# Output products split by heads, the logits' shift by halves, and two shared up-projections ahead of each expert loop

### What does this kernel compute?

```python
x = x + attn_a(layernorm(x))
x = x + ffn(layernorm(x))
x = x + attn_b(layernorm(x))
x = x + ffn(layernorm(x))

# attn_a, the end of it
out = jnp.einsum('bhqk,bhkd->bhqd', attn, v)          # 16 heads of 128
out = out.transpose(0, 2, 1, 3).reshape(B, S, H * D)
out = out * jax.nn.sigmoid(gate)
return out @ w_o.T                                    # sum over 16 heads

# ffn: 64 experts, top 4, capacity 32, hidden 64; 2 shared experts, hidden 256
logits = flat @ router_w.T
scores = jax.nn.softmax(logits, axis=-1)
_, topk_idx = jax.lax.top_k(logits + router_bias, K)
topk_w = jnp.take_along_axis(scores, topk_idx, axis=-1)
topk_w = topk_w / topk_w.sum(axis=-1, keepdims=True)
...
xg = flat[tok_table]
y = (silu(xg @ gate) * (xg @ up)) @ down              # by expert and slot
out = jnp.zeros_like(flat).at[tok_table.reshape(-1)].add((y * w_table[..., None]).reshape(-1, d))
out = out + sum_s (silu(flat @ sh_gate) * (flat @ sh_up)) @ sh_down
```

### What does the change do?

The output product of each tile is split in two: the first twelve heads (`project_early`, up to two steps sooner than the rest) and the last four (`project_late`, behind the values of its step). The shift of the logits by their maximum goes from one operation over eight tiles to two over four, the first before the second half's routing and the second behind the pairs' numbers, and the two exponentials follow all gates of the shared experts on ScalarE. In the second mixture block the first half's slot table stands before the turn of the second half. Two of the eight shared up-projections and their products with the gate stand ahead of each expert loop, in banks of their own.

```diff
@@ -46,7 +46,7 @@
 EG = P // CAP
 GROUPS = E // EG
 LOW = 15400
-ROUTE = 75
+ROUTE = 76
 FT = SF // P
 PAIRS = TOPK * N
 BUFFERS = 4
@@ -402,6 +402,8 @@
 
 
         LOGITS, POSITIONS, TABLE = (4, 2), (5, 0), (6, 7)
+        UPS_FIRST = 2
+        UP_BANK = ((5, 7, 0, 1, 2, 3, 0, 1), (5, 4, 0, 1, 2, 3, 0, 1))
         GATE_BANK = ((0, 3, 1, 2, 0, 3, 1, 2), (5, 6, 5, 6, 3, 5, 6, 3))
         GATE_AFTER = ((None,) * 4 + (0, 1, 2, 3), (None, None, 0, 1, None, 2, 3, 4))
 
@@ -821,14 +823,11 @@
                     silu_shared(1, 2)
                     silu_shared(1, 3)
                 xnT_copies(2 * l + 1, (2, 3))
-                for c in range(1 if l == 0 else 4, HIDDEN - 2):
+                for c in range(1 if l == 0 else 4, HIDDEN):
                     silu_shared(l, c)
-                act.wait_ge(shifted, l + 1)
                 for h in range(2):
-                    op = nc.scalar.activation(ex[:, h].rearrange("p e n -> p n e"), lg[:, h * ST:(h + 1) * ST], ACT.Exp)
-                op.then_inc(ex_done, 1)
-                for c in range(HIDDEN - 2, HIDDEN):
-                    silu_shared(l, c)
+                    act.wait_ge(shifted, 2 * l + h + 1)
+                    nc.scalar.activation(ex[:, h].rearrange("p e n -> p n e"), lg[:, h * ST:(h + 1) * ST], ACT.Exp).then_inc(ex_done, 1)
                 for it in range(GROUPS + 2):
                     if it < GROUPS:
                         g, u = it, l * GROUPS + it
@@ -1031,8 +1030,8 @@
                     dve.wait_ge(gate_done, k + 1)
                     dve.scalar_tensor_tensor(out=gated(k), in0=gated(k), scalar=1.0, in1=ps[:, 7, :], op0=ALU.add,
                                              op1=ALU.mult).then_inc(oT_done, 1)
-                if r >= LAST - ST + 1:
-                    add_output(r - (LAST - ST + 1))
+                if r >= LAST - ST:
+                    add_output(r - (LAST - ST))
                 if LAG <= r <= TILES:
                     turned()
                 if LAG <= r < TILES:
@@ -1097,12 +1096,13 @@
                                            pair_row[:, h, v].unsqueeze(1).broadcast_to([P, GROUPS, TOPK, ST]), ALU.mult))
                 link(dve.tensor_scalar(gmark[h][:, :, 3], gmark[h][:, :, 0], columns[:, 2:3], None, ALU.mult))
 
-            def shift(l):
-
-                bank = ps[:, LOGITS[l], :].rearrange("p (n e) -> p n e", e=E)
-                link(dve.tensor_reduce(rmax[:], bank, AX, ALU.max))
+            def shift(l, h):
+
+                at = slice(h * ST, (h + 1) * ST)
+                bank = ps[:, LOGITS[l], h * ST * E:(h + 1) * ST * E].rearrange("p (n e) -> p n e", e=E)
+                link(dve.tensor_reduce(rmax[:, at], bank, AX, ALU.max))
                 linked()
-                dve.tensor_tensor(lg[:], bank, rmax[:].unsqueeze(2).broadcast_to([P, NT, E]), ALU.subtract).then_inc(shifted, 1)
+                dve.tensor_tensor(lg[:, at], bank, rmax[:, at].unsqueeze(2).broadcast_to([P, ST, E]), ALU.subtract).then_inc(shifted, 1)
 
             def route_second(l, h):
 
@@ -1128,7 +1128,6 @@
                     dve.tensor_tensor(row_mark[h][:, j], iota_r[:], row[:, h, j:j + 1].broadcast_to([P, P, ST]),
                                       ALU.is_equal).then_inc(marked, 1)
 
-            add_output(ST - 1)
             add_output(ST)
             add_output(ST + 1)
             route_first(0, 0)
@@ -1244,8 +1243,8 @@
                 ln_apply(3, 1)
 
             def experts(l):
+                shift(l, 0)
                 route_first(l, 1)
-                shift(l)
                 route_second(l, 1)
                 dve.wait_ge(table_mm, l + 1)
                 link(dve.tensor_copy(found[:], ps[:, TABLE[l], 0:4 * GROUPS].rearrange("p (g v) -> p g v", v=4)))
@@ -1258,6 +1257,16 @@
                                               op0=ALU.mult, op1=ALU.add))
                 linked()
                 dve.tensor_tensor(pair_of[:], pair_no[:], empty[:], ALU.add).then_inc(pairs_ready, 1)
+                shift(l, 1)
+
+                def product(c):
+                    dve.wait_ge(sh_act, l * HIDDEN + c + 1)
+                    dve.wait_ge(sh_up, l * HIDDEN + c + 1)
+                    at = hsh[:, c % FT, (c // FT) * S:(c // FT + 1) * S]
+                    dve.tensor_tensor(at, at, ps[:, UP_BANK[l][c], :], ALU.mult).then_inc(sh_h, 1)
+
+                for c in range(UPS_FIRST):
+                    product(c)
                 for it in range(1, GROUPS + 3):
                     if it <= GROUPS:
                         g, u = it - 1, l * GROUPS + it - 1
@@ -1277,7 +1286,7 @@
 
                         h, c, piece = (it // 2 - 1) // 2 % 2, (it // 2 - 1) % 2, (it // 2 - 1) // 4
                         if it == 2:
-                            dve.wait_ge(ex_done, l + 1)
+                            dve.wait_ge(ex_done, 2 * (l + 1))
                         linked()
                         if piece == 0:
                             link(dve.tensor_tensor(weighed[:, h, c], hot[h][:, :, 2 * c:2 * c + 2],
@@ -1301,12 +1310,6 @@
                 linked()
                 assert done == (l + 1) * ROUTE, done
 
-                def product(c):
-                    dve.wait_ge(sh_act, l * HIDDEN + c + 1)
-                    dve.wait_ge(sh_up, l * HIDDEN + c + 1)
-                    at = hsh[:, c % FT, (c // FT) * S:(c // FT + 1) * S]
-                    dve.tensor_tensor(at, at, ps[:, c % 4, :], ALU.mult).then_inc(sh_h, 1)
-
                 def add_rows(n):
 
                     dve.wait_ge(rows_in[n], (l + 1) * 16)
@@ -1325,7 +1328,7 @@
                     if l == 0:
                         ln_tile(2, n)
 
-                for c in range(HIDDEN):
+                for c in range(UPS_FIRST, HIDDEN):
                     product(c)
                 add_rows(0)
                 for n in range(NT):
@@ -1370,19 +1373,29 @@
                     mm = pe.matmul(dst, xnT[:, st, k, n * P:(n + 1) * P], w, start=(k == 0), stop=(k == KT - 1))
                 return mm
 
-            def project_out(n):
-
+            def project_early(n):
 
                 if n == 0:
                     pe.wait_ge(ld_wo, 16)
-                    pe.wait_ge(oT_done, HEADS - REP)
-                if n == ST:
-                    pe.wait_ge(oT_done, HEADS)
+                    pe.wait_ge(norm_done, TILES * (REP + 1))
+                    pe.wait_ge(v_done, TILES)
+                if n == 2:
+                    pe.wait_ge(qkT_done, 2 * TILES)
+                if n % ST == 0:
+                    pe.wait_ge(oT_done, HEADS - (3 if n == 0 else 2) * REP)
                 if n >= len(OUT_BANK):
                     pe.wait_ge(x_added, n - len(OUT_BANK) + 1)
-                for h in range(H):
+                for h in range(H - REP):
+                    pe.matmul(ps[:, OUT_BANK[n % len(OUT_BANK)], 0:D], oT[:, 1 - n // ST, h, (n % ST) * P:(n % ST + 1) * P],
+                              wo[:, h], start=(h == 0), stop=False)
+
+            def project_late(n):
+
+                if n % ST == 0:
+                    pe.wait_ge(oT_done, HEADS - (1 - n // ST) * REP)
+                for h in range(H - REP, H):
                     mm = pe.matmul(ps[:, OUT_BANK[n % len(OUT_BANK)], 0:D], oT[:, 1 - n // ST, h, (n % ST) * P:(n % ST + 1) * P],
-                                   wo[:, h], start=(h == 0), stop=(h == H - 1))
+                                   wo[:, h], start=False, stop=(h == H - 1))
                 mm.then_inc(wo_mm, 1)
 
             def project_gate(k):
@@ -1396,8 +1409,6 @@
 
             def step(s, r, i=None):
                 J = REP + 1
-                if r == LAST - 1:
-                    project_out(ST - 1)
                 if LAG <= r < LAST - 1:
 
                     k = r - LAG
@@ -1429,9 +1440,10 @@
                         mm = pe.matmul(ps[:, 7, j * P:S], vA[:, st, j], pT[:, TURNED_AT[j]:TURNED_AT[j] + S - j * P],
                                        start=(j == 0), stop=(j == ST - 1))
                     mm.then_inc(pv_mm, 1)
-                if LAST - ST <= r < LAST - 1:
-
-                    project_out(r - (LAST - ST))
+                if r >= LAST - ST:
+                    project_late(r - (LAST - ST))
+                if r >= TILES:
+                    project_early(r - TILES)
 
                 def turn_last():
 
@@ -1514,6 +1526,8 @@
 
             def router(l, h):
                 pe.wait_ge(xnT_ready, (2 * l + 1) * NT // 2 + (h + 1) * ST // 2)
+                if h == 1:
+                    pe.wait_ge(shifted, 2 * l + 1)
                 if l == 0 and h == 0:
                     pe.wait_ge(ld_route, 9 * 16)
                 for n in range(h * ST, (h + 1) * ST):
@@ -1555,14 +1569,16 @@
                                    xnT[:, c // FT, k], start=(k == 0), stop=(k == KT - 1))
                 mm.then_inc(sh_gate, 1)
 
-            project_out(ST)
+            project_early(ST + 2)
+            project_late(ST)
             pe.wait_ge(gate_done, HEADS)
             turn_xn(1, 0)
```

(38 more changed lines are left out.)

### What did one profiled run look like?

The page is one execution under the profiler, slowest core; times in us unless marked ns, Lnnn a source line. Parts: engine busy times, 40 slices in busy tenths (PEclk is TensorE's granted clock), DMA queues, the critical chain, the costliest instruction groups (busy, mean ns, idle before and its releaser), DMA issues.

```text
span 747.7 us, 11929 instructions
## 1 busy us (share of the span) xinstructions
PE 692.2 (93%) x3946; PEld 433.0 (58%) x3946; DVE 531.6 (71%) x1894; ACT 336.1 (45%) x910; POOL 194.5 (26%) x270
## 2 busy tenths in 40 slices
PE   5789999999999999988999998999789999986998
PEld 2446656565655566656778864457345555553447
DVE  5978888888888888884222664757788785764755
ACT  2654555455545554554121043421557564523421
POOL 1411011101110111010000017743465742105752
PEclk9999999999999999999999997999999999997999
DMA  8701000010000000000005983361000000331345
GB/s 330 251 2 43 28 1 1 1 43 29 1 0 2 29 0 1 2 0 1 0 1 187 397 312 86 103 226 39 1 2 2 1 2 2 140 142 58 104 158 189
DMA packets 25612, 54.51 MB, mean 73 GB/s; under 512 B 3280, under 2 KB 20816, under 8 KB 25040
## 3 DMA queue, kind: packets, MB, share of 16 engines
q1 hardware_dynamic: 22192, 44.71, 16.5%
q0 software_dynamic: 3360, 9.05, 3.9%
HBM read 46.08 MB, written 11.53 MB: 77 GB/s over the span
## 4 chain that ended last, share of the span: by engine, by line
PE 42%; DVE 29%; ACT 16%; POOL 6%; issue 6%; DMA 1%; POOLq 0%; ACTq 0%; DVEq 0%
PE ps L1384 7%; ACT probs L693 7%; ACT nq L681 6%; DVE ps L867 4%; POOL hrs L535 4%; DVE probs L1025 4%; PE ps L1752 4%; PE ps L1805 4%; DVE hst L964 3%; PE ps L1775 3%; PE ps L1651 2%; DVE qT L975 2%; PE ps L1792 2%; DVE oT L1032 2%; ACT oT L670 2%
## 5 line engine op out<-in xcount | busy, mean ns | idle before, releaser
L867 DVE CUSTOM_DVE_ANT_0 ps<-ps,maskb 128x512 f32<-128x512 f32 (+3 forms) x256 | 119.3, 518 | 60.6 <-PE ps L1415 45.3
L535 POOL TENSOR_TENSOR hrs<-hve,half 128x5 f32<-128x5 f32 x32 | 37.7, 1179 | 271.8 <-DVE hneg L990 263.6
L1370 PE MATMUL ps<-w_qkv_a,xnT 128*128 128x512 f32 (+1 forms) x256 | 94.8, 497 | 3.8 <-ACT nq L681 3.2
L717 ACT COPY pT<-ps 128x512 f32<-128x512 f32 (+1 forms) x96 | 43.2, 523 | 107.0 <-PE ps L1502 107.0
L681 ACT ACTIVATE nq<-ps,hnm,hrs 128x128 f32<-128x128 f32 x160 | 59.2, 459 | 62.9 <-POOL hnm L537 58.5
L1415 PE MATMUL ps<-kT,qT 128*128 128x512 f32 (+3 forms) x256 | 74.6, 434 | 2.0 <-ACT pT L717 2.0
L1429 PE MATMUL ps<-pT,vA 128*128 128x512 f32 (+3 forms) x256 | 74.2, 433 | 0.0
L693 ACT ACTIVATE probs<-ps,negmax 128x512 f32<-128x512 f32 (+3 forms) x128 | 66.5, 558 | 8.1 <-DVE negmax L867 7.5
L1415 PEld LDWEIGHTS ps<-kT,qT 128*128 128x128 f32 x256 | 43.4, 190 | 40.4 <-issue 23.2
L1429 PEld LDWEIGHTS ps<-pT,vA 128*128 128x128 f32 x256 | 48.6, 190 | 27.1 <-issue 15.3
L1393 PE MATMUL ps<-xnT,w_gate 128*128 128x512 f32 x128 | 60.7, 598 | 0.0
(11 more groups left out here) (189 smaller groups left out, 1280.4 us busy)
## 6 DMA issues: line engine op xcount, KB each, us to landing
w_down<-in_w_down SPq DMA_DIRECT2D x2, 4096.0 KB, 13.9
pair_rows<-in_zeros SPq DMA_DIRECT2D x4, 1024.0 KB, 16.8
rows<-pair_rows SPq DMA_DIRECT2D x8, 512.0 KB, 5.4
xg<-pair_rows SPq DMA_DIRECT2D x8, 512.0 KB, 8.7
w_qkv_a<-in_w_qkv SPq DMA_DIRECT2D x4, 768.0 KB, 6.1
w_gate<-in_w_gate SPq DMA_DIRECT2D x4, 512.0 KB, 3.5
w_o<-in_w_o SPq DMA_DIRECT2D x1, 2048.0 KB, 12.9
xn_rows<-xn SPq DMA_DIRECT2D x4, 512.0 KB, 3.8
```

Of the source, the lines that this page charges most:

```text
L535: pool.tensor_tensor(hrs[:], hve[:], half[:, 0:REP + 1], ALU.pow).then_inc(head_pow, 1)
L867: return dve.tensor_tensor_reduce(out=scores, in0=scores, in1=maskb[:, S - (i4 + 1) * P:], scale=-1.0, scalar=HUGE, op0=ALU.add, op1=ALU.m ...
L1370: mm = pe.matmul(dst, xnT[:, st, k, n * P:(n + 1) * P], w, start=(k == 0), stop=(k == KT - 1))
```

### How fast was the old version?

| | before |
|---|---|
| median of 3 runs | 753.48 us |
| the profiled execution | 749.77 us, span 747.7 us |
| TensorE matmul busy | 692.2 us (93%) |
| VectorE busy | 531.6 us (71%) |
| ScalarE busy | 336.1 us (45%) |
| GpSimd busy | 194.5 us (26%) |
| TensorE in the chain that ended last | 42% (VectorE 29%, ScalarE 16%, GpSimd 6%) |
| scores of head 27 (step 32), 28 (step 33), 29 (step 34) start | 328.57, 340.90, 348.76 us |
| the last tile of V is copied (line 702) | starts at 334.62 us |
| span 329 to 341 | granted clock 0.86 |
| span 446 to 451, 451 to 456 | granted clock 0.81, 0.50 |
| span 671 to 681, 681 to 686 | granted clock 0.84, 0.50 |
| span 484 to 516, 712 to 747 | granted clock 1.00 |

### What was expected?

TensorE was taken to bound most, with two stretches hanging on VectorE and rows returning from memory. Gains of 1 (output products), 1 (first block) and 4 us (second), less 0.5, off 753.5 gave 748 us, range 742 to 754.

### What happened to the run time?

New time over old: 0.9922, so faster.

| | before | after |
|---|---|---|
| median of 10 runs, side by side | 751.03 us (747.78 to 755.04) | 745.22 us (742.51 to 747.67) |
| ratio | | 0.9922 (0.9902 to 0.9942) |
| the profiled execution | 749.77 us, span 747.7 | 746.83 us, span 744.7 |
| TensorE matmul, VectorE busy | 692.2, 531.6 us | 693.8, 532.6 us |

What follows compares the result with a forecast made beforehand.

Steps and rivals of the forecast that it cites:

- The split output products: First attention, steps 32 and 33: two early parts moved forward take 10.4 us out of what follows; gain 0 to 2, say 1 us.
- The routing: Both mixture blocks, router to gather: tokens come 0.6 us sooner in the first block, about 2.3 us in the second.
- a table load: Start of the expert loop: the Exp's table load, 1.28 us, now falls beside it; 0.5 us lost.
- The ups ahead of the loop: Before each first gather: two ups of 1.75 us fit; with sooner tokens, blocks keep about 1 and 4 us.
- The way to the other side: Idle near 430 us and behind loops lowers the clock, 1 to 4 us each; steps 32, 33 stretch; 757 us, slower 0.06.

### Why the total was right, and two of its terms wrong

The forecast was 5.5 us off a median of 753.5, 748 us; the kernel gained 5.8 us (ratio 0.9922, 0.9902 to 0.9942) and took 745.22 us beside 751.03. That 748 lies 2.8 us above the measured time comes mostly from its base, the median of three runs, 753.5 us, where ten gave 751.03. The main cause of the gain is the pair of shared up-projections ahead of each expert loop: alone they take 4.6 us off (ratio 0.9938, 0.9926 to 0.9951). The shorter routing alone takes 3.6 us off (0.9952, 0.9936 to 0.9968); the two intervals overlap, so which is the larger is likely and not certain. The split of the output products, made alone, adds 3.3 us (1.0044, 1.0027 to 1.0061). Without it the rest of the change ran at 0.9869 (0.9852 to 0.9886) of the time before. The forecast had 1 us for the split, 2.4 for the routing (0.6 and 2.3, less 0.5) and about 2.1 for the ups. So its total came out by luck: the errors of two terms cancelled.

**The split output products: said, about 1 us won; measured, 3.3 us lost. This step failed.** The forecast saw most of the account: two early parts of 5.2 us, put into steps 32 and 33 of the first attention, fill some idle time, and the first waits for the last copy of V. It held that the last addition, behind VectorE's routing, comes no sooner. With the split alone these two steps took 26.66 us instead of 20.19, 6.5 us more for the 10.4 us moved into them, and the last addition came 99.58 us behind the scores of step 32 instead of 100.12. So there was half a microsecond won up to there, and with the wait for V mended 2.9 (97.19 us). It was lost behind that point: TensorE stood idle for 1.73 us ahead of the turn of the second half, and from the turn to VectorE's second routing it took 5.91 us with the split alone, 6.63 with the whole change and 6.52 with the wait mended, where the kernel before took 4.54. What was left out of the sum is the clock behind such stretches, which the forecast put only among the ways to the other side. In the profile of the whole change it was down under the first early part as well (7.09 us, beside 5.42 with the split alone), and its last addition started at 430.01 us instead of 428.69.

Windows of the kernel with the change, then of the kernel before, then of the kernel with only the split (the stretch, its length, busy time of TensorE, its weight loads, VectorE, ScalarE and GpSimd, the granted clock, DMA):

```profile
434.00:440.00 6.00, 6.00 (x25) 3.69 (x25) 1.08 (x3) 1.57 (x3) 0.00 (x0) 0.72 1.21 421
...
662.00:668.00 6.00, 5.78 (x20) 4.21 (x21) 2.64 (x15) 0.17 (x1) 0.00 (x0) 0.59 0.26 87
```

```profile
434.00:440.00 6.00, 6.00 (x28) 3.61 (x27) 3.19 (x16) 1.19 (x2) 0.00 (x0) 1.00 1.17 432
...
662.00:668.00 6.00, 6.00 (x40) 4.79 (x40) 1.92 (x14) 1.11 (x3) 0.00 (x0) 1.00 0.26 87
```

```profile
662.00:668.00 6.00, 6.00 (x27) 4.96 (x25) 1.62 (x11) 0.00 (x0) 0.00 (x0) 0.52 0.16 53
```

The clock moves between full speed, 2.4 GHz, and half, 1.2 GHz; a stretch with 0.72 or 0.59 held both. In the first stretch one shared gate took 3.50 us instead of 1.88. In the Trainium skill, "TensorE: Matmul & The Clock Gate" (Part 1: The HAM clock gate) says that the slow clock is the default and recent activity releases it, and that the point where it changes varies from run to run; these traces agree: the clock was down behind 1.73 us without work, and it differed between two kernels whose instructions up to there are the same, the kernel before and the one with only the ups moved:

```profile
329.00:341.00 12.00, 9.45 (x36) 6.35 (x35) 7.35 (x21) 5.88 (x18) 1.30 (x2) 0.86 0.00 1
```

```profile
329.00:341.00 12.00, 9.45 (x42) 6.12 (x41) 8.32 (x24) 6.71 (x20) 0.93 (x2) 1.00 0.00 1
```

The second stretch is 220 us behind the split, in the second mixture block, where a kernel with the split issues the same work as its counterpart without it. All four profiled kernels that have the split show 0.50 to 0.59 from 662 to 668 us, and all four that have `project_out` whole show 1.00. From the turn to the gather it costs 1.7 us (20.10 for 18.42 us with the split alone), and 2.05 us beside the shorter routing (18.39 for 16.34). Beside the 3.3 us that the split costs by its ratio, that is over half, but it is read from single profiles. The idle stretch ahead of it is 1.95 us with the split alone and in the kernel before alike. With the slot table moved ahead of the turn there is none there, only 0.68 us behind the turn, and the clock still fell in the whole change (0.59) and not in the change without the split (1.00). Why it falls in the one and not in the other wasn't found.

The mean granted clock of every execution is on record and says more than one profile each. The kernel before had 0.976 to 0.979 in 18 of its 40 executions on two chips and 0.981 to 0.984 in the other 22, and the 18 were longer, by 1.0 us on one chip and 2.2 on the other (medians). With the split alone all twelve had 0.963 to 0.980, with the wait for V mended all twelve 0.972 to 0.979, and with the gate moved eight of twelve had 0.979 or less. So the lower clock isn't the split's own; with it, it comes more often. It isn't all of the cost either: the four executions of the split alone with the highest clock, 0.980, took 751.54 to 753.09 us, where those of the kernel before with 0.977 to 0.979 beside them took 750.23 to 751.89.

Two mends of the split tie its cost to idle time of TensorE and what follows from it. With the wait for V moved to the early part that needs it, the split cost nothing (ratio 1.0000, 0.9982 to 1.0017). With a shared gate moved into the idle stretch ahead of the turn, it ran at 1.0007 (0.9988 to 1.0025), and the way from the turn to the routing, which no longer holds that gate, fell from 5.91 to 4.15 us. Neither made the split pay. With the wait mended, VectorE began the second half's routing 106.66 us behind the scores of step 32, before 108.07 (the norm ahead of it was 0.5 us shorter too), so 1.4 us were won there, of 10.4 us of work moved forward; from the turn to the gather of the second block 1.7 us were lost again, with the clock at 0.50.

**The routing: said, tokens 0.6 and 2.3 us sooner, less 0.5 for a table load; measured, 3.6 us in all.** In the trace of the kernel with only the routing changed the tokens came 0.72 and 2.08 us sooner, so the two sizes were right. The table load of 1.28 us did move beside the start of the loop, but behind the second gather the kernel with only the routing changed took 64.01 us to the last row product and the kernel before 64.44: no 0.5 us was lost. Most likely the load sat where the loop waits for its gathers anyway, which start 1.3 us apart; that was not tried by itself. In the Trainium skill, "ScalarE: Activation LUTs" (What ACT_TABLE_LOAD costs) gives about 1,283 ns for the load alone, which these traces agree with at 1.28 us, and 2.66 us with a drain, which no row here shows. What is left of the 3.6 us, 0.8, is within its interval.

**The ups ahead of the loop: said, about 2 us left of them once the returned rows set the pace; measured, 4.6 us. This term was mis-sized.** (The difference of the medians is 3.9 us.) The forecast took the gathers and scatters on GpSimd as the limit behind the loop. They are: the row that is first scaled comes 47.13 us behind the first gather before and 46.91 with the ups alone, although TensorE was 5.0 us earlier there and then waited 2.12 us for it. But before the change the first row product stood 2.5 us behind that row in both blocks, so TensorE could come 2.5 us sooner without waiting for anything, and eight down products follow at 2.16 us each. The forecast let VectorE's additions set the end instead. With the whole change VectorE reaches the second half's norm at 518.09 us, 65.84 us behind the first gather, before 66.18, as forecast; but that norm isn't waited for, because TensorE projects the first half from 516.44 to 522 us in the meantime:

```profile
516.44 0.34 PE L1586 MATMUL ps<-b_bias,ones 128*128 128x384 bf16 x1 [0.73 <-ACT xnT L661]
```

Measured from the first gather, this first projection comes at 64.19 us instead of 66.95, 2.8 us sooner, where 1 us had been granted to the first block. In the second block the last row product comes 62.18 us behind the gather instead of 64.44, 2.3 us sooner. With the ups alone the first block kept less of it in the one profile, 0.9 us (66.02 for 66.95), because the down product behind the wait ran at a lower clock (3.56 us for 1.89); the first row product of the second block came 2.6 us sooner.

**The way to the other side.** As the strongest way to a slower kernel, 757 us, the forecast named idle stretches near 430 us and behind the loops that lower the clock, and steps 32 and 33 that stretch by more than they take off the rest. The stretch near 430 us came, and belongs to the 3.3 us of the split. The two steps didn't stretch by so much: they took 6.5 us more with the split alone, and 8.2 more with the whole change, where the clock was down, for 10.4 us moved into them. Behind the loops of the kernel with the change the clock stayed at full speed while the down products ran. The rest won more, so the kernel stayed faster.

### What carries over to other kernels?

Work moved into a wait is worth what the next meeting point lets through: look there for the slack between what arrives and what uses it (2.5 us here between a scaled row and its product), and for who really waits for the engine that ends last. Work moved forward on an engine pays by the idle time that it fills; here it left a hole of 1.73 us further on, and the clock behind the hole cost more than the move had won. A wait that covers several banks should stand ahead of the part that writes the bank in question (about 3.3 us here, for one line).

### What did the runs show of the hardware?

TensorE's clock fell behind idle stretches as short as 1.73 us, and one shared gate then took 3.50 us for 1.88. The same stretch of 1.95 us in the second block was followed by a clock of 0.50 to 0.56 in three kernels with the split and of 1.00 in two without it that have the same order of work there; with 0.68 us of idle time in its place it was 0.59 in one kernel and 1.00 in two. Over 329 to 341 us two kernels that are alike up to there had 0.86 and 1.00. Such a place can differ by 1.7 to 2 us, so a comparison of two single profiles there says little about the change; the mean clock of all executions says more.
